# Attention kernel: other order of first loads, of two evictions, of the mask's negatives and of the last round

### What is the reference?

```python
def proj(t, W, b):
    t = t.transpose(0, 2, 1) @ W.T + b
    return t.reshape(N, nc, CHUNK, H, Dh)
qh, kh, vh = proj(ctx, Wq, bq), proj(ctx, Wk, bk), proj(ctx, Wv, bv)
scores = jnp.einsum('bnqhd,bnkhd->bnhqk', qh, kh) * scale
scores = scores + jnp.where(km[:, :, None, None, :] > 0, 0.0, NEG)
attn = jax.nn.softmax(scores, axis=-1)
out = jnp.einsum('bnhqk,bnkhd->bnqhd', attn, vh).reshape(N, T, C)
out = (out @ W_out.T + b_out).transpose(0, 2, 1) * masks
out = out + x
mu = jnp.mean(out, axis=2, keepdims=True)
var = jnp.mean(jnp.square(out - mu), axis=2, keepdims=True)
return (out - mu) * jax.lax.rsqrt(var + EPS)
```

### What does the change do?

The first context block is loaded before the weights, the output weight and its bias behind the second block on a semaphore of their own; TensorE starts its projections when the input weight is split, and forms the output's bias later, in the last round before the first batch. VectorE instead of GpSimd makes the second half of the first low part. In each round ScalarE evicts the first of two projections ahead of the copy of the squares. GpSimd makes the mask's negatives ahead of the low part of the context. In the last rounds VectorE takes the low part of the attention before the statistics, and the last batch is normalised by three engines instead of two. The shift is made by two instructions of one column each.

```diff
@@ -100,6 +100,7 @@
         o_bank = banks("o_bank", 2)
 
         w_loaded = sem("w_loaded")
+        wo_loaded = sem("wo_loaded")
         ctx_loaded = [sem(f"ctx_loaded{j}") for j in range(BLOCKS)]
         mask_loaded = [sem(f"mask_loaded{j}") for j in range(BLOCKS)]
         x_loaded = [sem(f"x_loaded{j}") for j in range(2)]
@@ -111,6 +112,7 @@
 
         ctx_hi_done = sem("ctx_hi_done")
         ctx_lo_done = sem("ctx_lo_done")
+        ctx_lo_first = sem("ctx_lo_first")
         q_proj = sem("q_proj")
         k_proj = sem("k_proj")
         v_proj = sem("v_proj")
@@ -144,6 +146,7 @@
         rstd_done = sem("rstd_done")
         shift_done = sem("shift_done")
         z_done = [sem("z_done0"), sem("z_done1")]
+        z_vector = sem("z_vector")
 
         block = stack.enter_context(nc.Block())
 
@@ -181,16 +184,13 @@
 
         @block.sync
         def _(sp):
-            sp.dma_start(w_raw, w_in_t.rearrange("(h p) n -> p h n", p=P)).then_inc(w_loaded, 16)
-            sp.dma_start(wo_raw, w_out_t.rearrange("(h p) n -> p h n", p=P)).then_inc(w_loaded, 16)
-            sp.dma_start(b_cols[:, :], b_in).then_inc(w_loaded, 16)
-            sp.dma_start(bo_cols[:, :], b_out).then_inc(w_loaded, 16)
-
 
             def load_ctx(n):
                 if not block_there(0, n):
                     return
-                wait(sp, ctx_lo_done, 2 * (n - BLOCKS + 1))
+                wait(sp, ctx_lo_done, 2 * (n - BLOCKS + 1) - 1)
+                if n == BLOCKS:
+                    sp.wait_ge(ctx_lo_first, 1)
                 sp.dma_start(ctx_raw[:, n % BLOCKS, :, :],
                              ctx_in[bass.ds(n // BLOCKS, 1), :, n % BLOCKS * BLOCK:(n % BLOCKS + 1) * BLOCK].rearrange(
                                  "b (f p) t -> p (b f) t", p=P)).then_inc(ctx_loaded[n % BLOCKS], 16)
@@ -216,8 +216,17 @@
                 if not block_there(0, n):
                     return
                 batch, j = n // BLOCKS, n % BLOCKS
-                for f in range(HALVES):
-                    sp.wait_ge(z_done[f], n + 1)
+                if batch < BATCHES - 1:
+                    for f in range(HALVES):
+                        sp.wait_ge(z_done[f], n + 1)
+                else:
+
+                    if j < 3:
+                        sp.wait_ge(z_done[0], n + 1)
+                    if j >= 2:
+                        sp.wait_ge(z_done[1], n - 1)
+                    if j != 2:
+                        sp.wait_ge(z_vector, j + 1 if j < 2 else 3)
                 sp.dma_start(out[bass.ds(batch, 1), :, j * BLOCK:(j + 1) * BLOCK].rearrange(
                     "b (f p) t -> p (b f) t", p=P), y[:, batch % 2, :, j, :]).then_inc(out_stored[batch % 2][j], 16)
 
@@ -247,10 +256,16 @@
                         sp.dma_start(prob_t[target, u % 2, a, :, :],
                                      squares[source, u % 2, b, :, :]).then_inc(moved[u], 16)
 
-            for n in range(BLOCKS):
-                load_ctx(n)
-                if n < 2:
-                    load_mask(n)
+            load_ctx(0)
+            sp.dma_start(w_raw, w_in_t.rearrange("(h p) n -> p h n", p=P)).then_inc(w_loaded, 16)
+            sp.dma_start(b_cols[:, :], b_in).then_inc(w_loaded, 16)
+            load_mask(0)
+            load_ctx(1)
+            sp.dma_start(wo_raw, w_out_t.rearrange("(h p) n -> p h n", p=P)).then_inc(wo_loaded, 16)
+            sp.dma_start(bo_cols[:, :], b_out).then_inc(wo_loaded, 16)
+            load_mask(1)
+            load_ctx(2)
+            load_ctx(3)
             for n in range(2):
                 load_x(n)
                 load_mask(n + 2)
@@ -277,12 +292,14 @@
 
         @block.tensor
         def _(pe):
-            pe.wait_ge(w_loaded, 64)
-            for f in range(HALVES):
-                for h in range(HALVES):
-                    last = pe.matmul(o_bank[:, 1, f:f + 1], wo_raw[:, h, f * P:(f + 1) * P],
-                                     b_cols[:, 4 + h:5 + h], start=(h == 0), stop=(h == 1))
-            last.then_inc(pe_const, 1)
+            def output_bias():
+                pe.wait_ge(w_loaded, 32)
+                pe.wait_ge(wo_loaded, 32)
+                for f in range(HALVES):
+                    for h in range(HALVES):
+                        last = pe.matmul(o_bank[:, 1, f:f + 1], wo_raw[:, h, f * P:(f + 1) * P],
+                                         b_cols[:, 4 + h:5 + h], start=(h == 0), stop=(h == 1))
+                last.then_inc(pe_const, 1)
 
             def project_qk(B, n, f, proj, col):
                 terms = [(w_hi, ctx_hi), (w_lo, ctx_hi), (w_hi, ctx_lo)]
@@ -303,7 +320,9 @@
                     return
                 if f == 0:
                     pe.wait_ge(ctx_hi_done, count(B, 2 * BLOCKS, 2 * (n + 1)))
-                    pe.wait_ge(ctx_lo_done, count(B, 2 * BLOCKS, 2 * (n + 1)))
+                    pe.wait_ge(ctx_lo_done, count(B, 2 * BLOCKS, 2 * (n + 1)) - 1)
+                    if BLOCKS * B + n == 0:
+                        pe.wait_ge(ctx_lo_first, 1)
                 if block_there(B, n - 1):
                     pe.wait_ge(v_f_done, count(B, 2 * BLOCKS, 2 * (n - 1) + f + 1))
                 project_qk(B, n, f, k_proj, C)
@@ -329,6 +348,8 @@
                 if not block_there(B, m):
                     return
                 if f == 0:
+                    if BLOCKS * B + m == 0:
+                        pe.wait_ge(dve_const, 5)
                     pe.wait_ge(o_hi_done, count(B, UNITS, UPB * (m + 1)))
                 if block_there(B, m + 3):
                     pe.wait_ge(q_f_done, count(B, 2 * BLOCKS, 2 * (m + 3) + f + 1))
@@ -382,6 +403,8 @@
                 pe.wait_ge(v_f_done, 2 * n + h + 1)
                 pe.wait_ge(v_moved[n % V_RING], 32 * (n // V_RING + 1))
 
+                if n == 0:
+                    pe.wait_ge(dve_const, 5)
                 wait(pe, o_lo_done, UPB * n + h)
                 pe.wait_ge(moved[u % UNITS], 64 * (n // BLOCKS + 1))
                 for c in range(CPU):
@@ -395,9 +418,9 @@
                                              start=True, stop=True, skip_group_check=True)
                 last.then_inc(pv_done, 1)
 
-            pe.wait_ge(dve_const, 5)
             pe.wait_ge(pool_const, 2)
             open_banks()
+            pe.wait_ge(dve_const, 2)
 
             def steps(B):
                 for u in range(UNITS):
@@ -409,6 +432,8 @@
                         else:
                             project_k(B, j + 2, f)
                     probs_times_v(B, u - 2)
+                    if B < 0 and u == 6:
+                        output_bias()
                     for f in range(HALVES):
                         if h == 0:
                             project_v(B, j + 1, f)
@@ -495,6 +520,9 @@
                 if not block_there(0, n):
                     return
                 batch, j = n // BLOCKS, n % BLOCKS
+
+                if n == BLOCKS * BATCHES - 1:
+                    return
                 if j == 0:
                     act.wait_ge(rstd_done, batch + 1)
                     act.wait_ge(shift_done, batch + 1)
@@ -519,12 +547,14 @@
                         keys(B, j + 2, 1)
                     high_attention(B, u - 2)
                     lay_negatives(B, u + 2)
-                    copy_squares(B, u)
+
                     for f in range(HALVES):
                         if h == 0:
                             values(B, j + 1, f)
                         else:
                             queries(B, j + 2, f)
+                        if f == 0:
+                            copy_squares(B, u)
 
             batches(steps)
 
@@ -542,7 +572,8 @@
                 pool.tensor_tensor(part, part, slots(recip[:, u % 2, :]), ALU.mult).then_inc(norm_done, 1)
 
             def low_ctx(B, n, part):
-                if not block_there(B, n):
+
+                if not block_there(B, n) or (BLOCKS * B + n == 0 and part == 1):
                     return
                 pool.wait_ge(ctx_hi_done, count(B, 2 * BLOCKS, 2 * n + part + 1))
                 tokens = slice(part * UNIT, (part + 1) * UNIT)
@@ -577,7 +608,10 @@
                 if not block_there(0, n):
                     return
                 batch, j = n // BLOCKS, n % BLOCKS
-                if j == 0:
+
+                if batch == BATCHES - 1 and j < 2:
+                    return
+                if j == 0 or batch == BATCHES - 1:
                     pool.wait_ge(shift_done, batch + 1)
                 part = y[:, batch % 2, 1, j, :]
                 pool.tensor_scalar(part, part, rstd[:, 1:2], shift[:, 1:2], ALU.mult, ALU.add).then_inc(z_done[1], 1)
@@ -588,8 +622,8 @@
                     if u == 4:
                         reciprocal_std(B)
                     if h == 0:
+                        masked_keys(B, j + 1)
                         low_ctx(B, j + 2, 1)
-                        masked_keys(B, j + 1)
                     else:
                         add_residual(B, j - 2, 0)
                         add_residual(B, j - 2, 1)
```

(35 more changed lines are left out.)

### What did one profiled run look like?

One profiled execution on the slowest core, in us unless ns is written; L12 is line 12 of the kernel. 1 busy time (PEld: TensorE's weight loads), 2 busy tenths in 40 slices (PEclk: granted clock), 3 DMA queues, 4 the chain that ended last, 5 costly groups with the idle time before them and its releaser, 6 DMA issues.

```text
span 2036.0 us, 91518 instructions
## 1 busy us (share of the span) xinstructions
PE 1970.8 (97%) x40472; PEld 1595.7 (78%) x40472; DVE 1797.9 (88%) x2181; ACT 1569.9 (77%) x2177; POOL 1496.5 (73%) x1062
## 2 busy tenths in 40 slices
PE   6999999999999999999999999999999999999995
PEld 5787888877777788878778877878878778777883
DVE  4899999989889998999999999998999989898986
ACT  4787787877787777878777887777878778777783
POOL 4677777777777777777777777777777777776774
PEclk9999999999999999999999999999999999999997
DMA  4456666656665556666556555656655566655554
GB/s 156 115 149 171 180 181 180 170 153 175 179 178 162 162 170 177 182 174 174 156 175 187 172 172 170 169 167 189 179 165 160 168 178 177 180 163 158 165 149 144
DMA packets 242890, 342.55 MB, mean 168 GB/s; under 512 B 28992, under 2 KB 94784, under 8 KB 242496
## 3 DMA queue, kind: packets, MB, share of 16 engines
q1 hardware_dynamic: 242496, 336.71, 57.2%
HBM read 168.82 MB, written 67.11 MB: 116 GB/s over the span
## 4 chain that ended last, share of the span: by engine, by line
PE 71%; DVE 8%; ACT 8%; POOL 7%; issue 6%; DMA 0%; ACTq 0%; SPq 0%; POOLq 0%; DVEq 0%
PE proj_bank L291 26%; PE proj_bank L323 15%; PE proj_bank L344 15%; PE o_bank L393 8%; PE score_bank L362 7%; ACT prob_t L465 3%; POOL neg_rows L573 3%; POOL prob L542 2%; POOL ctx_lo L549 2%; DVE row_max L618 2%; DVE squares L641 2%; DVE stats L669 2%; DVE sums L629 2%; ACT score_bank L441 1%; ACT k_f L482 1%
## 5 line engine op out<-in xcount | busy, mean ns | idle before, releaser
L542 POOL TENSOR_TENSOR prob<-prob,recip 128x1024 f32<-128x1024 f32 x256 | 487.8, 1906 | 457.3 <-DVE recip L633 457.3
L618 DVE TENSOR_REDUCE row_max<-score_bank 128x16 f32<-128x1024 f32 x256 | 313.2, 1223 | 168.8 <-PE score_bank L362 168.6
L449 ACT ACTIVATE prob<-prob 128x1024 f32<-128x1024 f32 x256 | 271.5, 1060 | 232.2 <-DVE prob L622 232.2
L549 POOL TENSOR_TENSOR ctx_lo<-ctx_raw,ctx_hi 128x512 fp32r<-128x512 f32 x256 | 332.2, 1298 | 67.3 <-ACT ctx_hi L429 66.2
L291 PE MATMUL proj_bank<-ctx_hi,w_hi 128*128 128x512 f32 x1024 | 347.9, 421 | 6.8 <-ACT v_f L490 5.6
L559 POOL TENSOR_TENSOR y<-y,x_raw 128x512 f32<-128x512 f32 x256 | 325.9, 1295 | 7.5 <-DVE y L660 7.4
L291 PE MATMUL proj_bank<-ctx_lo,w_hi 128*128 128x512 f32 x1024 | 321.9, 396 | 1.0 <-issue 1.0
L622 DVE TENSOR_TENSOR prob<-score_bank,row_max 128x1024 f32<-128x1024 f32 x256 | 313.5, 1225 | 8.8
L291 PE MATMUL proj_bank<-ctx_hi,w_lo 128*128 128x512 f32 x1024 | 319.5, 393 | 1.1 <-issue 1.1
L641 DVE STREAM_TRANSPOSE squares<-prob 128x1024 f32<-128x1024 f32 x256 | 315.9, 1234 | 1.5 <-POOL prob L542 1.5
L629 DVE TENSOR_REDUCE sums<-prob 128x16 f32<-128x1024 f32 x256 | 304.9, 1191 | 2.2 <-ACT prob L449 2.2
(11 more groups left out here) (44 smaller groups left out, 3702.2 us busy)
## 6 DMA issues: line engine op xcount, KB each, us to landing
ctx_raw<-ctx SPq DMA_DIRECT2D x128, 512.0 KB, 6.1
x_raw<-x SPq DMA_DIRECT2D x128, 512.0 KB, 5.1
prob_t<-squares SPq DMA_DIRECT2D x1024, 64.0 KB, 2.5
out<-y SPq DMA_DIRECT2D x128, 512.0 KB, 7.1
mask_all<-mask SPq DMA_DIRECT2D x128, 256.0 KB, 4.3
v_x<-v_f SPq DMA_DIRECT2D x256, 128.0 KB, 3.5
y<-w_in_t SPq DMA_DIRECT2D x1, 768.0 KB, 4.3
y<-w_out_t SPq DMA_DIRECT2D x1, 256.0 KB, 4.2
```

The source lines that it names most:

```text
L542: pool.tensor_tensor(part, part, slots(recip[:, u % 2, :]), ALU.mult).then_inc(norm_done, 1)
L549: pool.tensor_tensor(ctx_lo[:, n % 2, :, tokens], ctx_raw[:, n % BLOCKS, :, tokens], ctx_hi[:, n % 2, :, tokens].bitcast(F32), ALU.subtrac ...
L618: dve.tensor_reduce(row_max[:, :].rearrange("p (r c) -> p r c", c=CPU), rows, AX_X, ALU.max).then_inc(max_done, 1)
```

### How fast was the old version?

| what | before |
| --- | --- |
| median of 3 runs | 2043.45 us (2041.29 to 2044.07) |
| profiled execution | 2037.81 us, its span 2036.0 us |
| TensorE busy | 1970.8 us (97%) |
| VectorE busy | 1797.9 us (88%) |
| ScalarE busy | 1569.9 us (77%) |
| GpSimd busy | 1496.5 us (73%) |
| TensorE in the chain that ended last | 71% of the span |

### What did the forecast say?

TensorE, busy 97% of the span, was taken to bound the kernel nearly everywhere. Savings of 5 us at the start, 6 in steady rounds and 2 at the end, 13 off 2043.45, gave 2030.5 us, range 2023 to 2038.

### Faster or slower?

New time over old: 0.9898, so faster.

| what | before | after |
| --- | --- | --- |
| median of the timed runs, same chip | 2043.76 us (2041.29 to 2049.55, 4 runs) | 2024.26 us (2020.27 to 2026.28, 4 runs) |
| ratio to before, 95% interval | | 0.9898 [0.9872, 0.9924] |
| profiled execution | 2037.81 us, span 2036.0 us | 2024.09 us, span 2022.3 us |
| TensorE busy | 1970.8 us (97%) | 1967.5 us (97%) |
| VectorE busy | 1797.9 us (88%) | 1764.8 us (87%) |

The kernel is faster by 1.0%, 20.8 us of 2043.76 by the ratio. The 13 us of the forecast were too few.

A forecast was written before the change was run, and what follows sets the result against it.

The forecast's parts named there:

- the steady term: Steady rounds: first eviction ahead of the squares' copy removes most of TensorE's 5.8 and 4.1 us waits; 6 us saved overall.
- The start: Before the first scores: new load and split order, later bias products and earlier negatives together save 5 us.
- three from the new first loads: Start: context loaded first, only the input weight split before TensorE goes; first projection near 10 instead of 13.10, about 3 us saved.
- 2.88 from the negatives: Start: negatives ahead of low parts on GpSimd let the first seeding go early; TensorE's 2.88 us loss goes almost wholly.
- 1 for the bias products: Start: bias products, 1.87 us at a cold clock, move ahead of the first value projection and give back about 1 us.
- The end: Last rounds: most of the 1.43 us wait goes, last normalisation on three engines ends 0.8 us earlier; 2 us together.
- The way to be slower: ScalarE waits for the first projection, delaying exponentials; 0.05 us in each of 256 rounds, 2049 us; slower by over 0.2%: 0.05.

### Why the prediction fell short

The forecast was 13 us faster: 5 at the start, 6 in the steady rounds, 2 at the end. By the ratio, 20.8 us went. The direction and the main mechanism were right; the step that failed is the size of the steady term, 6 us, from which part of the listed waits had been taken off as coming back elsewhere. Two smaller steps were wrong as well.

**The main cause is that ScalarE's evictions no longer make TensorE wait, and this was mis-sized: about 15.5 us by the batches, not 6.** Before, TensorE stood twice in a batch for the first of two evictions, which ScalarE reached only after a 1.05 us copy of the squares: 0.17 us before a key projection and 0.24 before an output projection. With the eviction moved ahead of the copy and nothing else changed, the kernel took 2026.95 us against 2044.46 on the same chip, a ratio of 0.9908 [0.9888, 0.9928], and a quiet batch (one without other stalls) fell from 61.46 to 60.94 us. Half a microsecond in each of 31 batches is 15.5 us, most of what the whole change gained. The timed runs put the same edit at 18.8 us, with 14.7 to 22.9 inside the interval, and its trace shows no gain at the start. So that 15.5 and the 5.6 us of the profiled start add up to 21.1, near the 20.8 measured for the whole change, is partly luck. The two profiled executions differ by 13.7 us only: 5.6 by the eighth of VectorE's 256 maxima, 8.5 from there to the last one, and 0.4 lost at the end. The one of after had 15.9 us of stalls without a releaser between 100 and 1900 us (those of 0.3 us or more), the one of before 10.7.

The prediction had found both waits and then took too little of them. They were listed with 5.8 and 4.1 us between 200 and 1900 us, 9.9 in 1700 of the 2036 us, so some 12 us over all; from that "some" was held back as coming again elsewhere. With the order changed the two waits did not come again. And the gain exceeds the listed idle: in the quiet batch 0.37 us was idle and 0.50 was won. The rest, 0.13 us, was listed as busy (61.09 us before, 60.96 after, for the same products at a granted clock of 1.00). So a list of waits was too low here as a measure of what closing them gains.

**How the gaps hang together.** Nothing about ScalarE's work as a whole was short (77% busy); once in a batch it ran late. Two things made it late: laying the mask's negatives into the score banks (the seeding) waited 0.78 us for GpSimd to make them, and then the normalisation waited 0.46 us for the shift. These lines of the kernel before show both, and the two gaps of TensorE.

```profile
996.46 1.03 ACT L441 ACTIVATE score_bank<-neg_rows 128x1024 f32<-128x1024 f32 x1 [0.78 <-POOL neg_rows L573]
...
997.88 1.91 POOL L542 TENSOR_TENSOR prob<-prob,recip 128x1024 f32<-128x1024 f32 x1 [1.45 <-DVE recip L633]
998.25 1.55 DVE L686 SCALAR_TENSOR_TENSOR shift<-mean_var,rstd 128x2 f32<-128x2 f32 x1
998.37 1.06 ACT L490 ACTIVATE v_f<-proj_bank 128x512 f32<-128x512 f32 x2
999.09 0.70 PE L291 MATMUL proj_bank<-ctx_hi,w_hi 128*128 128x512 f32 x2 [0.17 <-ACT v_f L490]
...
999.90 0.82 ACT L502 ACTIVATE y<-y,shift,rstd 128x512 f32<-128x512 f32 x1 [0.46 <-DVE shift L686]
...
1006.97 0.70 PE L344 MATMUL proj_bank<-o_hi,wo_hi 128*128 128x512 f32 x2 [0.24 <-ACT q_f L473]
```

The shift, two elements a partition, starts in the middle of GpSimd's division and ends with it. The gap at 999.09 comes before the shift matters, so making the negatives earlier cures it; the next, at 1006.97 for the query eviction, comes after. With only the negatives made ahead of the context's low part, the first gap vanished and the second grew from 0.24 to 0.42 us at an unchanged batch of 61.44 to 61.54 (0.9992 [0.9978, 1.0006]). With only the shift made by two short instructions, the second vanished and the first stayed (61.24 to 61.4, 0.9986 [0.9971, 1.0001]). With both, and the evictions in their old order, the batch was 61.00 and the ratio 0.9938 [0.9913, 0.9963]. So there are two independent cures, the eviction order by itself or negatives and shift together, and the change holds both: with the eviction order taken out of it, it still took 2032.01 us against 2046.69 (0.9925 [0.9901, 0.9949]). Their gains do not add up, as there is only the one pair of gaps to close.

**The start: right in its sum by the trace, wrong in its parts.** Five microseconds were forecast: three from the new first loads and 2.88 from the negatives, less 1 for the bias products. Measured, the first loads alone gave nothing (2045.56 us against 2044.46, 1.0008 [0.9992, 1.0023]). In the whole change the cast of the input weight, on which the three rested, started at 7.93 us instead of 7.08, as the weight's load now stands behind 512 KB of context. With the first loads alone the first projection came 1.7 us earlier, not 3, and the first scores, still held up by the negatives, came 0.26 earlier; the bias products in their new place take about 0.8. The negatives are what frees the first scores: with them alone these came at 21.81 us instead of 25.80, of which 0.8 is an earlier landing of the unchanged loads. Closing that gap also spared a slow stretch of TensorE behind it. These are the windows 27 to 37 us of the kernel before and of the one after (us, TensorE busy, granted clock, DMA share, GB/s).

```profile
27.00:37.00 10.00, 10.00 (x109) 0.88 0.27 80
```

```profile
27.00:37.00 10.00, 8.36 (x167) 1.00 0.14 46
```

Before, TensorE had idled 2.88 us just ahead of 25.80, and the clock granted over the next stretch was 0.88 on the mean, between the 1.2 and the 2.4 GHz level; after, with no idle there, it was 1.00. By these rows the slow clock cost about 1.2 us (an estimate, 0.12 of 10 us), some half of the 2.6 by which the lead grew from 3.0 us at the first scores to 5.6 at the eighth maximum; the rest isn't told apart. Nor is the slow stretch always spared: with negatives and shift together the first scores came at 23.39 us, the granted clock fell to 0.66 from 37 to 42 us, and the lead at the eighth maximum was 2.3. How much of the start holds in the timed runs stays open: the negatives alone show 5.3 us in their trace and 0 to 4.5 within the interval of their ratio.

**The end gave nothing, where 2 us were expected.** The low part of the attention was moved ahead of the statistics only in the rounds after the last batch, but the wait of 1.43 us falls in the last round of the last batch itself, where the order is the old one; it was still there with 1.47. The prediction took the new order to hold in that round too. The normalisation on three engines did end sooner, 2.7 us after the shift instead of 3.3, but the first of the four last stores was issued no sooner (1.3 us after the shift's start, before 1.1), and from there the stores filled the DMA engines. These are windows behind the last normalisation, of the kernel after and then of the one before (DMA share and GB/s are the last two numbers):

```profile
2018.00:2020.00 2.00, 0.00 (x0) 0.00 (x0) 0.00 (x0) 0.00 (x0) 0.00 (x0) 0.50 1.02 379
```

```profile
2032.00:2034.00 2.00, 0.00 (x0) 0.00 (x0) 0.00 (x0) 0.00 (x0) 0.00 (x0) 0.50 1.02 380
```

The last 2 MB go out at 380 GB/s with all DMA engines busy, in both kernels. From the issue of the first of these stores to the end it is 7.4 us in both, and from the shift to the end 8.7 us against 8.5.

**The way to be slower did not come.** ScalarE was feared to stand waiting for a projection with the copy queued behind it, at 0.05 us in each of 256 rounds, for 2049 us. With the eviction order alone the quiet batch lost its full half microsecond. The sum of that rival was off as well: 256 times 0.05 us is 12.8, which would have given back the forecast gain and no more, some 2043 us.

**What stays open.** With the eviction moved ahead only in the rounds that evict values, the trace shows the gap only moved (11.2 us of waits for queries, batch 61.46 to 61.51), and yet the ratio was 0.9955 [0.9936, 0.9974], 9 us less. With it moved only in the rounds that evict queries, the batch fell to 61.2, which is worth 8 us, and the ratio was 0.9986 [0.9972, 1.0000], 3 us less. So single ratios of these kernels differ from what their quiet batches say by some 3 to 9 us. The mean batch of a trace is 0.5 to 1.0 us longer than its quiet one (62.03 against 61.46 before), that is 15 to 30 us an execution, much of it at stalls without a named releaser. The traces do show what these stand beside. This line of the page of after is the queue that loads instructions (packets, MB, share of the DMA engines).

```profile
q8 instruction: 319, 5.23, 1.0%
```

Its packets, of 16 KB, come about 6 us apart. In the ten traces TensorE has 104 stalls of 0.3 us or more without a releaser between 100 and 1900 us, and every one of them ends 1.2 to 1.7 us after such a packet has landed. So TensorE seems to wait there for its own next instructions; this is read from the traces, and no run changed the loading to test it. A long stall can also cost more than its length. These are the windows of one in the kernel after, 2.77 us long, and of the stretch soon behind it (TensorE busy, granted clock, DMA share, GB/s):

```profile
400.00:402.80 2.80, 0.10 (x9) 1.00 0.38 105
405.00:407.50 2.50, 2.50 (x22) 0.50 0.83 225
```

The granted clock fell to 0.50, the 1.2 GHz level, and the batch took 66.31 us, 5.4 more than a quiet one. In the kernel before, a stall of 1.81 us at 408 us left the clock at 1.00, and the batch took 63.53, 2.1 more. Whether such stalls differ enough between the kernels for the 3 to 9 us stays open, as each kernel has a single trace.

### What carries over to other kernels?

Where one engine evicts for a nearly full TensorE, put the eviction that frees the next bank ahead of work with rounds of slack, and don't take the listed waits for the most that can be won: here 0.37 us of listed idle in a batch gave 0.50. A gap closed at one place can open at the next wait of the same late engine, so look at the length of the whole period, not at the wait that vanished. Work off the critical path of a start or an end (loads behind a slower wait, arithmetic ahead of saturated stores) can be sped up without moving the time.

### What did the runs show of the hardware?

An instruction on 2 elements a partition took 1.54 us on VectorE in the 31 batches where GpSimd was dividing, and 0.16 the one time it was not. Two column instructions in its place took 0.20 us each at the median (0.32 the pair), though GpSimd ran the same division beside them (kernel after):

```profile
1234.99 1.91 POOL L572 TENSOR_TENSOR prob<-prob,recip 128x1024 f32<-128x1024 f32 x1 [1.34 <-DVE recip L673]
```

```profile
1235.38 0.32 DVE L727 TENSOR_SCALAR shift<-mean_var,rstd 128x1 f32<-128x1 f32 x2
```

The Trainium skill, page "SBUF — State Buffer", section "SBUF: two separate sides", says that VectorE and GpSimd share a pair of ports by an exclusive lock, and that a VectorE instruction with two SBUF inputs competes for it with a GpSimd instruction that reads SBUF. The trace agrees: the old form, with two tensor inputs, ended 0.01 us after GpSimd's division (999.80 against 999.79), and the new one, with its second operand given as a column of scalars, was not held up.
